# Early steps of an adaLN block: where the decay series, the taps' sum and the gates are formed

### What does this kernel compute?

```python
mod = (silu(c) @ wmod).reshape(B, 6, 1, -1)              # c: 4x256, wmod: 256x1536
sa, ca, ga, sb, cb, gb = (mod[:, q] for q in range(6))
ga = (2 * (ga >= 0) - 1) * maximum(abs(ga), 0.25)        # the gates; gb alike
h = layernorm(x) * (1 + ca) + sa
x = x + ga * attn(h)
h = layernorm(x) * (1 + cb) + sb
x = x + gb * tanh(h @ w0 @ w1 @ w2 + bias)

def attn(x):
    h = layernorm(x) * n1w + n1b
    tau, dt = softplus(log_tau), softplus(log_dt)        # 64 values, one value
    K = mix @ exp(-(tau * dt)[:, None] * t[None, :])     # taps, 256 x 2048
    x = x + causal_convolution(h, K) + D * h
    g = gelu(layernorm(x) * n2w + n2b @ fc1_w.T + fc1_b) @ fc2_w.T + fc2_b
    return x + g
```

### What was edited?

- The series' running value `q` lies in PSUM (`series`) and no longer in SBUF; its last four operations stand behind `rest_of(-1, 1)`, which writes the negated mean times reciprocal deviation (nmr) of a step.
- The normalization shift of step 0 (`rest_of(0, 0)`) stands ahead of the taps.
- The addition of D to the first tap reads the product in PSUM and no longer its copy in kpad.
- Between steps 1 and 2, VectorE copies the 128 x 32 columns of the modulation to SBUF; the gates are formed from that copy behind bank 8 of the Toeplitz stage, and stored by the sync queue behind bank 13 and no longer before the loads of the Toeplitz blocks.
- TensorE multiplies the identity by itself ten times before its first transpose.

```diff
+WARM_UP = 10
+        mod_c = tile(ctx, "mod_c", [P, 4, KB, B])
+        series = ps[:, SIDE_BANK, 3 * P:3 * P + 2]
...
             store_toep(1)
-            store_gates()
...
                     load_weights(q + 2)
+                if n == 13:
+                    store_gates()
                 if n == GATE_BANK:
...
-            absx, y, den, s, s2, q, pos = (spl[:, i, :] for i in range(7))
+            absx, y, den, s, s2, total, pos = (spl[:, i, :] for i in range(7))
+            q = series
...
                 chain(v.scalar_tensor_tensor(q, q, 1.0 / (2 * j + 1), s2, ALU.add, ALU.mult))
+
+            rest_of(-1, 1)
+
             chain(v.scalar_tensor_tensor(q, q, 1.0, s, ALU.add, ALU.mult))
             chain(v.tensor_scalar(pos, logs[:, :], 0.0, None, ALU.max))
-            chain(v.scalar_tensor_tensor(q, q, 2.0, pos, ALU.mult, ALU.add))
-            chain(v.scalar_tensor_tensor(nega[:, 0:1], q[:, 0:1], -1.0, q[:, 1:2], ALU.mult, ALU.mult))
-
-            rest_of(-1, 1)
+            chain(v.scalar_tensor_tensor(total, q, 2.0, pos, ALU.mult, ALU.add))
+            chain(v.scalar_tensor_tensor(nega[:, 0:1], total[:, 0:1], -1.0, total[:, 1:2], ALU.mult, ALU.mult))
...
             def gate_columns():
-                v.wait_ge(columns_mm, 1)
-                ga_c, sb_ps, cb_ps, gb_c = (mod_columns[:, q, :, :] for q in range(4))
+                v.wait_ge(columns_out, 1)
+                ga_c, sb_ps, cb_ps, gb_c = (mod_c[:, q, :, :] for q in range(4))
...
+            rest_of(0, 0)
+
             v.wait_ge(wz_tr, 1)
...
-            v.tensor_tensor(kpad[:, :, HALF - 1], kpad[:, :, HALF - 1], dcol[:, 0, :], ALU.add).then_inc(k_ready, 1)
-            rest_of(0, 0)
+            v.tensor_tensor(kpad[:, :, HALF - 1], side[:, 2 * P:3 * P].rearrange("p (k d) -> p k d", k=KB)[:, :, 0], dcol[:, 0, :], ALU.add) \
+                .then_inc(k_ready, 1)
             step(1, 1)
-            gate_columns()
+            v.wait_ge(columns_mm, 1)
+            v.tensor_copy(mod_c[:, :, :, :], mod_columns).then_inc(columns_out, 1)
             sweep(v, step, **dict(FIRST_STEPS, last=G - 2))
...
                     v.tensor_tensor(hc, hc, bank, ALU.add).then_inc(conv_added, 1)
+                if n == 8:
+                    gate_columns()
...
+            pe.wait_ge(ident_set, 1)
+            for n in range(WARM_UP):
+                mm(tr[:, 1, 0:P], ident[:, :], ident[:, :], True, True)
             pe.wait_ge(sil_step, 3)
-            pe.wait_ge(ident_set, 1)
...
-                    pe.wait_ge(gates_set, 1)
+                    pe.wait_ge(columns_out, 1)
```

More of the change, by code:

```diff
@@ L198, in adaln_block @@
         columns_mm, gate_step, gates_set = sem("columns_mm"), sem("gate_step"), sem("gates_set")
+        columns_out = sem("columns_out")
         decay_done, mix_tr, mix_step, wz_tr, wz_done, dg_done = (sem("decay_done"), sem("mix_tr"), sem("mix_step"),
```

### What did one profiled run look like?

The page is one execution under the profiler, slowest core; times in us unless marked ns, Lnnn a source line. Parts: engine busy times, 40 slices in busy tenths (PEclk is TensorE's granted clock), DMA queues, the critical chain, the costliest instruction groups (busy, mean ns, idle before and its releaser), DMA issues.

```text
span 666.3 us, 11787 instructions
## 1 busy us (share of the span) xinstructions
PE 602.3 (90%) x4377; PEld 535.8 (80%) x4377; DVE 510.2 (77%) x762; ACT 335.7 (50%) x629; POOL 305.2 (46%) x186
## 2 busy tenths in 40 slices
PE   5568787699995999999999999999999999999974
PEld 2546555588994889899898998999989989899873
DVE  5889999954435688887878878788887787886864
ACT  3469998701103434745537446464364543745433
POOL 5679899617675131432334324333253233441332
PEclk9579899998996999999999999999999999999996
DMA  6899202419633000202202022020120210202201
GB/s 202 241 239 246 4 1 59 101 40 207 171 95 126 1 1 1 64 1 64 63 0 63 0 63 63 0 63 28 35 63 0 63 46 17 63 0 64 64 1 63
DMA packets 57640, 44.75 MB, mean 67 GB/s; under 512 B 24453, under 2 KB 55306, under 8 KB 57610
## 3 DMA queue, kind: packets, MB, share of 16 engines
q1 hardware_dynamic: 57298, 44.33, 24.4%
q10 hardware_dynamic: 312, 0.01, 0.0%
HBM read 31.73 MB, written 12.60 MB: 67 GB/s over the span
## 4 chain that ended last, share of the span: by engine, by line
PE 75%; DVE 8%; POOL 8%; issue 4%; ACT 2%; DMA 1%; SPq 0%; POOLq 0%; ACTq 0%; DVEq 0%
PE ps L1105 43%; PE ps L1290 28%; POOL z L524 4%; POOL h L540 3%; PE ps L1278 2%; PE ps L1267 2%; DVE ps L784 1%; DMA w_raw<-in_L_attn_fc_w_dram 1%; DVE spl L891 1%; DVE ym L829 1%; POOL rstd L534 1%; ACT z L615 1%; PE ps L1209 1%; ACT fT L707 0%; DVE hid_lo L980 0%
## 5 line engine op out<-in xcount | busy, mean ns | idle before, releaser
L702 ACT ACTIVATE gel<-ps,fc1b_c 128x512 f32<-128x512 f32 x128 | 87.4, 684 | 199.5 <-PE ps L1105 187.1
L1290 PE MATMUL ps<-fc_hi,hid_lo 128*128 128x256 f32 x512 | 145.2, 284 | 0.0
L1290 PE MATMUL ps<-fc_lo,hid_hi 128*128 128x256 f32 x512 | 144.6, 282 | 0.0
L1290 PE MATMUL ps<-fc_hi,hid_hi 128*128 128x256 f32 x512 | 144.1, 282 | 0.1
L1105 PE MATMUL ps<-g_hi,fc_hi 128*128 128x512 f32 x256 | 106.4, 416 | 2.5 <-DVE g_lo L980 2.5
L568 POOL TENSOR_TENSOR xr<-s,xr 128x1024 f32<-128x1024 f32 (+1 forms) x17 | 38.7, 2277 | 149.5 <-DVE s L1038 149.5
L1004 DVE CAST hid_hi<-gel 128x512 fp32r<-128x512 f32 x128 | 54.6, 426 | 67.7 <-ACT gel L702 67.7
L1105 PE MATMUL ps<-g_lo,fc_hi 128*128 128x512 f32 x256 | 106.4, 415 | 0.0
L1105 PE MATMUL ps<-g_hi,fc_lo 128*128 128x512 f32 x256 | 106.3, 415 | 0.0
L980 DVE TENSOR_TENSOR hid_lo<-gel,hid_hi 128x512 fp32r<-128x512 f32 x128 | 99.5, 777 | 4.4
L1290 PEld LDWEIGHTS ps<-fc_lo,hid_hi 128*128 128x128 f32 x512 | 96.3, 188 | 3.4
(11 more groups left out here) (147 smaller groups left out, 1217.9 us busy)
## 6 DMA issues: line engine op xcount, KB each, us to landing
h<-in_L_attn_x_dram SPq DMA_DIRECT2D x16, 512.0 KB, 5.1
toep<-toep_d SPq DMA_DIRECT2D x32, 256.0 KB, 4.7
xr<-in_L_attn_x_dram SPq DMA_DIRECT2D x16, 512.0 KB, 4.6
out_dram<-tb SPq DMA_DIRECT2D x15, 512.0 KB, 3.2
toep_d<-kpad SPq DMA_DIRECT2D x2, 2048.0 KB, 12.9
w_raw<-in_L_attn_fc_w_dram SPq DMA_DIRECT2D x8, 256.0 KB, 4.6
wm<-in_L_wmod_dram SPq DMA_DIRECT2D x1, 1024.0 KB, 11.7
wm<-in_L_wmod_dram SPq DMA_DIRECT2D x2, 256.0 KB, 3.6
```

Source lines behind the costliest of these rows:

```text
L702: act.activation(gel[:, m % 2, :], f1[:, m % 2, :], ACT.Gelu, bias=fc1b_c[:, m:m + 1]).then_inc(gelu_done, 1)
L1290: last = pe.matmul(by_batch(acc)[:, b, :], g[:, ring, b * P:(b + 1) * P], w[:, m, :], start=m == 0 and n == 0 and b % 2 == 0, stop=m == MB ...
```

### What were the times without the change?

| | |
|---|---|
| time, median of 3 runs | 668.02 us (667.26 to 668.31) |
| profiled execution: its own time, its span | 668.01 us, 666.3 us |
| TensorE busy | 602.3 us (90%) |
| VectorE busy | 510.2 us (77%) |
| ScalarE busy | 335.7 us (50%) |
| GpSimd busy | 305.2 us (46%) |
| mean granted TensorE clock | 0.954 |

### What happened to the run time?

The kernel now needs 1.3% more time.

The changed kernel takes 676.96 us (674.04 to 679.19) against 668.16 us of the kernel before: ratio 1.013, 95% interval 1.0086 to 1.0174. It is slower, by 8.8 us, where 4.5 us of gain were forecast.

A forecast was written before the change was run, and what follows sets the result against it. The early stage was taken as bound by a loop of VectorE's statistics, GpSimd's power and two passes, and ScalarE's normalization. 668.0 less 6.5 early gain plus 2 given back made 663.5 us, range 660.0 to 667.0.

The forecast's parts named there:

- Early gain of 6.5 us: Early stage: moving the gates out of the loop gives 5 us, the series and shift 1.5 us.
- The series: Early stage: eight steps from PSUM at 0.2 us each, shift some 3 us earlier; only 1 to 2 us carried, SBUF tail maybe held.
- VectorE has idle time for the gates in the Toeplitz stage: Toeplitz stage: VectorE can form the gates there in idle time; no cost counted for it.
- What is given back, 2 us: Toeplitz stage: six small stores between weight loads hold the sync queue and may delay the last load, 2 us.
- The other side: Toeplitz stage: stores hold the queue 12.93 us, TensorE waits 9 us, only 6 us gained early: 671 us; slower, chance 0.06.
- The ten products on TensorE: TensorE, before its first transpose: ten identity products, counted as nothing to half a microsecond.

### Why was the prediction wrong?

**The main cause of the outcome.** The changed kernel is 8.8 us slower because the gates' six stores, 3072 pieces of 4 bytes, were moved to where TensorE waits for DMA. There the DMA engines moved 49 GB/s or less for some 17 us; the last weight block landed 20.78 us after its issue, and a stretch of 70 products grew from 4.26 to 19.30 us. With the same bytes at the same place in one store of 128 pieces of 96 bytes, the stretch took 4.30 us and the kernel 662.25 us (its gates lie in another order than the loads behind expect, so its output is another). So 14.7 us go with the small pieces, the rest of the change gains 5.9 us, and 8.8 us of loss are left. With only the place of the stores changed in the kernel before, it took 682.53 us against 667.95.

**Early gain of 6.5 us: right.** The prediction took 5 us for the gates, which lay between a shift and the next statistics in a loop without slack, and 1.5 us for the rest. The Toeplitz stage began 6.29 us earlier. With the gates put back where they were, it began 1.18 us earlier and the kernel was 1.2 us faster (0.5 to 2.5), so 5.1 us are the gates' and the rest is near the 1.5. GpSimd's first pass alone starts at 13.89 us before, at 14.35 after and at 13.46 with the gates put back, so these figures are good to about 1 us, and the agreement of 6.29 with 6.5 may be in part luck.

**The series: right in size and in its limit.** Of the eight steps in SBUF two took 1.98 and 2.27 us and six 0.16 each, 5.46 us in all; from PSUM all eight took 1.57 us (0.2 each were expected). But the two long holds only moved: the tail in SBUF was held as feared. The operation on the logs took 1.96 us while GpSimd's pass ran from 17.63 to 19.97 us, and the last product 2.25 us under the pass from 20.11 to 22.46; such operations take 0.16 to 0.18 us alone. So the decay's coefficient came at 22.47 us, two later than the 20.52 before, though the shift in front came 2.8 us earlier, and GpSimd then idled 4.45 us for VectorE's next statistics. The Trainium skill (SBUF — State Buffer, "SBUF: two separate sides") says that VectorE and GpSimd share a pair of ports as an exclusive lock, held for a whole instruction, which operations with two SBUF inputs or in a two-port mode need; the trace agrees, since both held operations end with GpSimd's pass, 2.25 us instead of 0.16.

**VectorE has idle time for the gates in the Toeplitz stage: right.** They took 3 us there, from 151.5 to 154.5 us. With the 128 larger pieces, the stage was 1.75 us longer than before, which is the most that they can cost; the forecast had counted nothing.

**What is given back, 2 us: the step that failed.** The prediction took 2 us for the stores holding the sync queue and so delaying the last of the weight loads. The last weight load did come late, but the stretch lost 15.0 us, and the queue was not the main reason: with the stores put behind that load, 673.02 us were still taken. For the queue the row of the kernel before, 12.93 us of issue, was put down to the large store ahead of it. That part fits: issue took 3.89 us after. But what the stores cost is the DMA engines' time, which the sum has no term for, and no row of the issue shows that. The trace of the kernel before did. Its DMA view from 56 to 111 us, in slices of 1.375 us (busy tenths, GB/s), shows the large store end after eight slices and the engines stay half busy at 10 GB/s and less for five more:

```profile
DMA  6799999856543000000000000000000000000000
GB/s 121 256 306 282 279 265 247 201 10 2 1 1 0 0 0 0 0 0 0 0 0 0 0 0 12 0 0 0 0 0 0 0 0 0 0 0 0 0 0 0
```

Those five slices, some 7 us, are the stores: 3184 packets of 4 bytes start from 66.5 to 75 us, and 27 in the ten microseconds before. Nothing waited for DMA there. In the changed kernel, from 165 to 195 us in slices of 0.75 us, the same signature stands among the weight and Toeplitz loads:

```profile
DMA  6999999927699999999900999650337799999940
GB/s 97 333 234 188 209 9 24 0 0 0 1 6 6 17 11 17 22 22 38 27 0 22 49 22 44 27 27 11 55 75 175 182 294 239 238 224 262 251 93 16
```

The engines are busy at 49 GB/s or less for 17 us. The packets of three windows, from 66.5 to 75 us before, then from 168 to 178 us and from 178 to 187 us after:

```profile
DMA packets 3521, 0.10 MB, mean 12 GB/s; under 512 B 3521, under 2 KB 3521, under 8 KB 3521
DMA packets 3307, 0.25 MB, mean 25 GB/s; under 512 B 3138, under 2 KB 3289, under 8 KB 3306
DMA packets 119, 0.26 MB, mean 29 GB/s; under 512 B 55, under 2 KB 55, under 8 KB 119
```

Among the loads the small packets took 10 us to start. In the 9 us behind them hardly any are left, and still the loads' packets of 4 KB took 1.83 us in the mean, against 0.27 us from 104 to 168 us. Why the loads stay slow that long is not shown. So the 7 us at the old place were a sign and a lower bound, not the price. The Trainium skill (DMA: Bandwidth & Descriptors, "Rules for kernel authors") says that a DMA whose last dimension isn't contiguous becomes one descriptor for each element, and that small transfers are to be coalesced; the trace agrees, with 12 KB in 3072 pieces, 3138 packets under 512 bytes from 168 to 178 us, and 15 us lost that came back with 128 pieces.

**The other side was named, and its price set too low.** The prediction's strongest way to a slower kernel was TensorE waiting about 9 us for the stores, 671 us, because they hold the queue; a slower kernel got a chance of 0.06. The effect came by the engines, with 15 us in the profiled execution.

**The ten products on TensorE: nothing or half a microsecond was forecast.** They were not timed by themselves, so their worth isn't shown. They ran from 1.43 to 6.07 us, and the first product of the modulation took 1.16 us for its four parts, while all eight took 3.58 us before; the second then waited for its weights.

**What isn't settled.** With the stores behind the last weight block, 673.02 us are left, 10.8 more than with 128 pieces. Part is that block, issued ahead of the stores and still landing after 12.01 us; part are gaps of 5.2 us in which TensorE waits for nothing that the profile shows. The trace shows something that could cause such gaps. The DMA views have a queue of instructions (packets, MB, share of 16 engines' time); it is shown for the changed kernel from 168 to 178 us, with 128 pieces from 164 to 194 us, and with the stores behind the last weight block from 165 to 195 us:

```profile
q8 instruction: 1, 0.02, 7.2%
q8 instruction: 4, 0.07, 1.0%
q8 instruction: 2, 0.03, 0.5%
```

In the changed kernel one packet of 16 KB on this queue took 11.44 us, from 170.15 to 181.59 us, where its other 19 took 0.88 to 1.37 us; TensorE's gaps lie between 175 and 185 us. With only the stores' place changed one took 9.87 us; with 128 pieces none took more than 1.46 us. So a fetch of instructions was held up while the small pieces ran. That they were TensorE's isn't shown, and with the stores behind the last weight block the longest took 1.46 us and the gaps were there all the same: their cause stays open.

### What carries over to other kernels?

A store of many small pieces is priced by its pieces and by what else needs the DMA engines at that time, not by its bytes nor by the time of its issue. Before moving one, read the DMA view at its old place: engines that are busy at a few GB/s show the time that it takes of them, here 7 us. Beside loads it cost 15 us, so that time is a lower bound. If it must stand among loads, give it long pieces first. The early gain of about 6 us was real, and 662.25 us is the time with 128 pieces; a kernel with the right output also needs loads that read the gates in that order, and what these cost was not measured.

### What did the runs show of the hardware?

- Six stores of 512 pieces of 4 bytes kept the engines half busy at 10 GB/s and less for some 7 us where they ran alone; among loads the engines moved 49 GB/s or less for 17 us. One store of 128 pieces of 96 bytes with the same bytes left no mark that the windows show (share 0.57 against 0.58, 145 against 147 GB/s in the stretch behind it).
- A 256 KB load issued 0.63 us ahead of them was held up too, 12.01 us to land, where a load took 4.6 us in the median and 8.6 us at most before.
- A 16 KB packet of the instruction queue took 11.44 us among them, and 0.88 to 1.37 us otherwise in the same execution.
- While they ran, TensorE had gaps between products without a semaphore, 8.2 us in the changed kernel and 5.2 us with the stores two banks later.
- TensorE's clock fell with the idle time: 0.63 granted over the lost stretch, of which 0.50 (1.2 GHz, the lower of its two levels) from 185 to 192 us, and 0.86 in the one behind it, where before it was 1.00 (2.4 GHz) in both; four transposes took 1.12 us instead of 0.66, and the last stretch 22.60 us instead of 22.04.
